# Context of a gated attention block: head-major regrouping by transfers instead of TensorE transposes, denominators inverted as one block

### What is the reference?

```python
B, S, D, H, M, E, K = (4, 256, 256, 16, 2, 8, 2)   # S is not used: 512 tokens come in
KD = D // H
...
mha_probs = jax.nn.softmax(jnp.mean(n1, axis=1) @ mha_rw + mha_rb, axis=-1)
q = jnp.einsum('btd,mdhk->mbhtk', n1, mha_wq) + mha_bq[:, None, :, None, :]
kk = jnp.einsum('btd,mdhk->mbhtk', n1, mha_wk) + mha_bk[:, None, :, None, :]
v = jnp.einsum('btd,mdhk->mbhtk', n1, mha_wv) + mha_bv[:, None, :, None, :]
scores = jnp.einsum('mbhtk,mbhsk->mbhts', q, kk) / jnp.sqrt(jnp.float32(KD))
attn = jax.nn.softmax(scores, axis=-1)
ctx = jnp.einsum('mbhts,mbhsk->mbthk', attn, v)
mha_out = jnp.einsum('mbthk,mhkd->mbtd', ctx, mha_wo) + mha_bo[:, None, None, :]
x = x + jnp.einsum('mbtd,bm->btd', mha_out, mha_probs)
...   # layer norm, two of eight experts
```

### Which lines change?

- The turns of C (L1393), the divide into CN (L1033 to L1036) and the turns of CN (L1401) go. Instead SyncE's queue sends each round's C: one transfer takes the four rows of denominators to a block DEN (8 rows of 256), four take the 16 channels of each head to their place in ctxT. The moves of rounds 0 to 2 stand behind the stacking of rounds 5 to 7, the others behind all stacking and the load of the next x.
- The denominators of four rounds are inverted in one instruction on 64 partitions by 256 (once at step 46, once after the last step), spread by eight transfers (four on SyncE's queue, four on ScalarE's), each row to 16 partitions, and ctxT is scaled by one instruction (first side, step 58) or two (second side).
- Channels of ctxT are in another order, so MWO is loaded in it; the value bias goes through MWO once, at the start, into mbo_row.
- The output product goes over k outermost, the first two k before the second side is scaled.
- At the first step of a round, the two blocks of scores for row maxima come ahead of the wait for the transferred maxima.
- The load of the MLP weights stands behind the spreads.

```diff
@@
+        def spread(eng, b, side, before, tiles):
+            eng.wait_ge(den_inverted.sem, den_inverted.at(b, side + 1))
+            if side:
+                eng.wait_ge(ctxT_made.sem, ctxT_made.at(b, 1))
+            elif before is not None:
+                eng.wait_ge(stored.sem, stored.at(before, 2 * 16))
+            width = T // CHUNKS
+            for j in tiles:
+                for c in range(CHUNKS):
+                    row0 = SIDE + NJ * CHUNKS * ROUNDS_OF_SIDE * side + CHUNKS * j + c
+                    src = DEN[row0:row0 + NJ * CHUNKS * (ROUNDS_OF_SIDE - 1) + 1:NJ * CHUNKS, :]
+                    src = src.rearrange("p (a t) -> p a t", a=1).broadcast_to((ROUNDS_OF_SIDE, KD, width))
+                    dst = den_inv[SIDE * (j // 2):SIDE * (j // 2) + SIDE, j % 2, c * width:(c + 1) * width]
+                    eng.dma_start(dst, src).then_inc(den_spread[j % 2].sem, 16)
...
@@ SyncE
+            def move_context(b, r):
+
+                sp.wait_ge(c_copied.sem, c_copied.at(b, r + 1))
+                side, n, q = r // ROUNDS_OF_SIDE, r % ROUNDS_OF_SIDE, r % 2
+                row0 = SIDE + NJ * CHUNKS * r
+                sp.dma_start(DEN[row0:row0 + NJ * CHUNKS, :], C[KD:KD + QUAD * (NJ - 1) + 1:QUAD, q, :]).then_inc(c_moved[q].sem, 16)
+                for j in range(NJ):
+                    at0 = SIDE * (j // 2) + KD * n
+                    sp.dma_start(ctxT[at0:at0 + KD, 2 * side + j % 2, :], C[QUAD * j:QUAD * j + KD, q, :]).then_inc(c_moved[q].sem, 16)
...
+                    if r >= 5:
+                        move_context(b, r - 5)
...
                     load_x(after)
-
+                for r in range(HT - 5, HT):
+                    move_context(b, r)
+                    if r == ROUNDS_OF_SIDE:
+                        spread(sp, b, 0, before, (0, 1))
+                spread(sp, b, 1, before, (0, 1))
+                if after is not None:
                     sp.wait_ge(scored.sem, scored.at(b, 2 * STEPS))
                     load_mlp(after)
...
@@ ScalarE
                         if r >= 3:
-                            act.wait_ge(c_turned.sem, c_turned.at(b, r - 2))
+                            act.wait_ge(c_moved[(r - 1) % 2].sem, c_moved[(r - 1) % 2].at(b, 5 * 16 * ((r - 3) // 2 + 1)))
                         act.activation(C[:, (r - 1) % 2, :], PS[:, 6, :], ACT.Copy).then_inc(c_copied.sem, 1)
+                    if s == INVERT_STEP + 4:
+                        spread(act, b, 0, before, (2, 3))
...
                     exp_kq(after)
+                spread(act, b, 1, before, (2, 3))
+                if after is not None:
                     copy_ek(after)
...
@@ VectorE
+                def invert(side):
+
+                    for q in range(2):
+                        dve.wait_ge(c_moved[q].sem, c_moved[q].at(b, 5 * 16 * ROUNDS_OF_SIDE // 2 * (side + 1)))
+                    n = NJ * CHUNKS * ROUNDS_OF_SIDE
+                    rows = DEN[SIDE + n * side:SIDE + n * side + n, :]
+                    nc.vector.reciprocal(rows, rows).then_inc(den_inverted.sem, 1)
...
-                    r = s // PER_ROUND - 2
-                    if s % PER_ROUND == 0 and 0 <= r < HT:
...
-                        dve.wait_ge(c_turned.sem, c_turned.at(b, r + 1))
-                        linked(nc.vector.reciprocal(denom[:, :, :], ct[:, :, :, KD]))
...
-                        nc.vector.tensor_tensor(cn, ct[:, :, :, 0:KD], dn, ALU.mult).then_inc(cn_made.sem, 1)
...
+                    if s == INVERT_STEP:
+                        for m in range(M):
+                            nc.vector.tensor_copy(mix_col[SIDE * m:SIDE * m + SIDE, :], mprob[SIDE * m:SIDE * m + SIDE, m:m + 1])
+                        invert(0)
+                    if s == SCALE_STEP:
+                        for q in range(2):
+                            dve.wait_ge(den_spread[q].sem, den_spread[q].at(b, 2 * CHUNKS * 16))
+                        nc.vector.scalar_tensor_tensor(ctxT[:, 0:2, :], ctxT[:, 0:2, :], mix_col[:, 0:1], den_inv[:, :, :],
+                                                       ALU.mult, ALU.mult).then_inc(ctxT_made.sem, 1)
+
+                invert(1)
+                for q in range(2):
+                    dve.wait_ge(den_spread[q].sem, den_spread[q].at(b, 2 * 2 * CHUNKS * 16))
+                    nc.vector.scalar_tensor_tensor(ctxT[:, 2 + q, :], ctxT[:, 2 + q, :], mix_col[:, 0:1], den_inv[:, q, :],
+                                                   ALU.mult, ALU.mult).then_inc(ctxT_made.sem, 1)
...
@@ TensorE
                 if before is None:
-                    spin(SPIN_BANK, SPINS["ff"])
...
+                    for m in range(M):
+                        side = slice(SIDE * m, SIDE * m + SIDE)
+                        for k in range(NJ):
+                            a = pe.matmul(PS[:, MIX_BANK + m, 0:D], COLS[side, COL["mbv"] + k:COL["mbv"] + k + 1].broadcast_to((SIDE, P)),
+                                          MWO[side, k, :], start=(k == 0), stop=(k == NJ - 1))
+                    a.then_inc(bias_mixed, 1)
...
-                    if 0 <= s < STEPS and s % PER_ROUND == 0:
-                        pe.wait_ge(max_stacked[r % 2].sem, max_stacked[r % 2].at(b, 16 * (r // 2 + 1)))
                     if s >= 2 and s % 2 == 0:
                         value_product((s - 2) // NJ - 1, (s - 2) % NJ // 2)
+                    opens = 0 <= s < STEPS and s % PER_ROUND == 0
+                    if opens:
+                        for half in range(2):
+                            if m < STEPS:
+                                score_for_max(m, half)
+                        pe.wait_ge(max_stacked[r % 2].sem, max_stacked[r % 2].at(b, 16 * (r // 2 + 1)))
...
-                        for t in range(NT):
-                            a = pe.transpose(PS[:, 7, t * P:(t + 1) * P], C[:, (r - 1) % 2, t * P:(t + 1) * P], ident[:, :])
-                        a.then_inc(c_turned.sem, 1)
...
-                pe.wait_ge(cn_made.sem, cn_made.at(b, HT))
-                for j in range(NJ):
-                    for t in range(NT):
-                        a = pe.transpose(PS[:, 4 + j, t * P:(t + 1) * P], CN[:, t, j * P:(j + 1) * P], ident[:, :])
-                    a.then_inc(cn_turned.sem, 1)
                 if after is not None:
                     pe.wait_ge(ekT_made.sem, ekT_made.at(after, ND))
-                    pe.wait_ge(q_exp_made.sem, q_exp_made.at(after, ND))
-                for h in range(2):
-
-                    for j in range(NJ):
...
+                for k in range(NJ):
+                    if k != 1:
+                        pe.wait_ge(ctxT_made.sem, ctxT_made.at(b, max(k, 1)))
+                    for t in range(NT):
+                        if after is not None and k == 0 and t == 2:
+                            pe.wait_ge(q_exp_made.sem, q_exp_made.at(after, ND))
+                        a = pe.matmul(PS[:, t, 0:D], ctxT[:, k, t * P:(t + 1) * P], MWO[:, k, :],
+                                      start=(k == 0), stop=(k == NJ - 1))
+                        if k == NJ - 1 and t % 2:
+                            a.then_inc(mo_done.sem, 1)
```

More of the change, by code:

```diff
@@ L61 @@
 GROUP_SHIFT = (0, 0, 4, 4)
+SIDE = P // 2
+ROUNDS_OF_SIDE = HT // 2
+CHUNKS = 2
+INVERT_STEP, SCALE_STEP = 46, 58
+MIX_BANK = 6
 HALF_TILES = (slice(0, 2), slice(2, 4))
@@ L72 @@
 SPIN_BANK, LAST_SPIN_BANK = 6, 5
-SPINS = {"start": 5, "keys": 1, "y": 1, "ln1": 3, "ff": 2, "ln2": 2, "sums": 2, "weights": 4}
+SPINS = {"start": 5, "keys": 1, "y": 1, "ln1": 3, "ln2": 2, "sums": 2, "weights": 4}
 QK_BANKS = (2, 3, 4, 5, 6, 7, 3, 4)
@@ L83 @@
 NCOLS = sum(n for _, n in VECTORS)
-DVE_LINKS = 45
+DVE_LINKS = 37
 FRONT_LINKS = 10
@@ L177, in build @@
         sum_wide = at("sum_wide", rm, [P, ND, P])
-        denom = sb("denom", [P, NT, NJ])
+        DEN = at("DEN", rm, [P, T // CHUNKS])
+        mix_col = sb("mix_col", [P, 1])
         xs = sb("xs", [P, NT, D])
@@ L185, in build @@
         nat = at("nat", rn, [P, NT, D])
-        CN = at("CN", rn, [P, NT, NJ * P])
-        X12 = sb("X12", [P, NT, D])
+        ctxT = at("ctxT", rn, [P, NJ, T])
+        rx = region(NT * D * 4)
+        X12 = at("X12", rx, [P, NT, D])
+        den_inv = at("den_inv", rx, [P, 2, T])
         ra = region(4 * NJ * T * 4)
@@ L227, in build @@
         EW2 = [at("EW2a", rc, [P, NF, D]), at("EW2b", rn + 4096, [P, NF, D])]
-        ctxT = at("ctxT", ra + 16384, [P, NJ, T])
         POS = at("POS", rb, [P, NT, T])
@@ L337, in build @@
         c_copied = count("c_copied", HT)
[L338 to L341, removed]
+        c_moved = [count(f"c_moved{q}", 5 * 16 * HT // 2) for q in range(2)]
+        den_inverted = count("den_inverted", 2)
+        den_spread = [count(f"den_spread{q}", 2 * 2 * CHUNKS * 16) for q in range(2)]
+        ctxT_made = count("ctxT_made", 3)
+        bias_mixed = sem("bias_mixed")
+        bias_added = sem("bias_added")
         mo_done = count("mo_done", 2)
@@ L393, in load_vectors @@
```

(60 more changed lines are left out.)

### What does the profiler show before the change?

How to read it: one execution, slowest core, us unless ns; L and a number is a source line. 1 busy time by engine, 2 the same in 40 slices (tenths; PEclk the granted TensorE clock), 3 DMA queues, 4 the chain that set the end, 5 groups by cost and what they waited for, 6 DMA issues and landing times.

```text
span 959.7 us, 12655 instructions
## 1 busy us (share of the span) xinstructions
PE 910.2 (95%) x4129; PEld 538.2 (56%) x4129; DVE 629.1 (66%) x1277; ACT 416.7 (43%) x789; POOL 104.7 (11%) x108
## 2 busy tenths in 40 slices
PE   8998899999999989999899999999999998999988
PEld 4756445446757545544876644554676754555445
DVE  6767888864735688883662688886473568888231
ACT  3012277672321256766221237677231135777520
POOL 5311000000321000000420100000032100000000
PEclk9999999999999999999999999999999999999999
DMA  7301687502200587802020269850220057870020
GB/s 242 75 1 30 101 109 94 89 2 88 88 1 1 100 105 107 110 25 89 14 78 1 48 96 114 99 90 3 88 88 0 1 97 98 116 88 3 2 88 22
DMA packets 45472, 64.62 MB, mean 67 GB/s; under 512 B 9910, under 2 KB 33884, under 8 KB 45148
## 3 DMA queue, kind: packets, MB, share of 16 engines
q1 hardware_dynamic: 43800, 63.22, 37.4%
q10 hardware_dynamic: 1412, 0.53, 0.2%
q0 software_dynamic: 192, 0.01, 0.0%
HBM read 25.40 MB, written 2.10 MB: 29 GB/s over the span
## 4 chain that ended last, share of the span: by engine, by line
PE 73%; DVE 10%; DMA 6%; issue 5%; ACT 4%; SPq 2%; POOL 0%; DVEq 0%; ACTq 0%
PE PS L1106 33%; PE PS L1340 11%; PE PS L1300 10%; PE PS L1316 9%; DMA QS<-max_rows 4%; DVE neg_max L980 4%; PE PS L1412 3%; SPq L443 2%; ACT PROB L733 2%; DMA KS<-k_parts 1%; PE PS L1393 1%; PE PS L1154 1%; PE PS L1196 1%; PE PS L1193 1%; PE PS L1194 1%
## 5 line engine op out<-in xcount | busy, mean ns | idle before, releaser
L980 DVE TENSOR_REDUCE neg_max<-PS 128x1 f32<-128x512 f32 x512 | 321.4, 680 | 49.6 <-PE PS L1300 46.4
L733 ACT ACTIVATE PROB<-PS 128x512 f32<-128x512 f32 x512 | 272.2, 601 | 112.2 <-PE PS L1316 111.1
L1300 PE MATMUL PS<-KS,QS 96*128 96x512 f32 x384 | 175.5, 473 | 8.0 <-DMA KS<-k_parts 4.4
L1316 PE MATMUL PS<-QS,KS 98*128 98x512 f32 x384 | 151.8, 402 | 0.8 <-ACT PROB L733 0.8
L1340 PE MATMUL PS<-PROB,V 128*17 128x512 f32 x1024 | 133.9, 598 | 6.2 <-DMA QS<-max_rows 5.4
L1300 PEld LDWEIGHTS PS<-KS,QS 96*128 96x128 f32 x384 | 71.7, 188 | 105.2 <-DVE neg_max L980 80.0
L535 POOL TENSOR_TENSOR rstd<-var_eps,minus_half 128x2 f32<-128x2 f32 (+1 forms) x40 | 32.1, 803 | 661.8 <-DVE var_eps L810 661.8
L1316 PEld LDWEIGHTS PS<-QS,KS 98*128 98x128 f32 x384 | 72.2, 190 | 18.0 <-ACT PROB L733 8.8
L628 ACT ACTIVATE geluT<-PS 128x512 f32<-128x512 f32 x32 | 19.1, 597 | 104.8 <-PE PS L1106 104.8
L1106 PE MATMUL PS<-actT,W 128*128 128x512 f32 x128 | 56.0, 595 | 1.1 <-ACT actT L665 1.1
L1106 PE MATMUL PS<-W,hT 128*128 128x256 f32 x256 | 56.0, 379 | 0.9 <-DVE hT L923 0.9
(11 more groups left out here) (165 smaller groups left out, 1192.4 us busy)
## 6 DMA issues: line engine op xcount, KB each, us to landing
W<-in_L_xattn_w SPq DMA_DIRECT2D x8, 1024.0 KB, 7.5
QS<-q_parts SPq DMA_DIRECT2D x64, 128.0 KB, 4.6
KS<-k_parts SPq DMA_DIRECT2D x64, 128.0 KB, 4.7
QS<-q_parts SPq DMA_DIRECT2D x64, 64.0 KB, 2.3
KS<-k_parts SPq DMA_DIRECT2D x64, 64.0 KB, 2.3
QS_lent<-q_parts SPq DMA_DIRECT2D x32, 128.0 KB, 4.9
KS_lent<-k_parts SPq DMA_DIRECT2D x32, 128.0 KB, 4.9
x_in<-in_x SPq DMA_DIRECT2D x4, 512.0 KB, 3.5
```

What stands on the lines that cost most here:

```text
L733: act.activation(PROB[:, blk % 2, s % NJ, half, :], PS[:, SCORE_BANK + u % SCORE_BANKS, :], ACT.Exp, scale=KD ** -0.5).then_inc(exped.sem, 1)
L980: nc.vector.tensor_reduce(neg_max[:, g % 2, c:c + 1], PS[:, n % MAX_BANKS, :], AX.X, ALU.max, negate=True).then_inc(max_red.sem, 1)
L1300: pe.matmul(PS[:, n % MAX_BANKS, :], QS[slot][0:ROW_MAX, j, t * P:(t + 1) * P], KS[slot][0:ROW_MAX, j, :], start=True, stop=True).then_inc ...
L1316: pe.matmul(PS[:, SCORE_BANK + u % SCORE_BANKS, :], KS[slot][0:ROWS, j, st * P:(st + 1) * P], QS[slot][0:ROWS, j, :], start=True, stop=Tru ...
```

### How long did it take before?

| | before |
|---|---|
| median of 3 runs | 962.84 us (960.22 to 964.96) |
| the profiled execution | 961.44 us, span 959.7 us |
| granted TensorE clock, mean | 0.998 of full |
| PE busy | 910.2 us (95%) |
| PEld busy | 538.2 us (56%) |
| DVE busy | 629.1 us (66%) |
| ACT busy | 416.7 us (43%) |
| chain that ended last, by engine | PE 73%, DVE 10%, DMA 6%, issue 5%, ACT 4%, SPq 2% |

### What did the forecast say?

TensorE was taken to bound the attention rounds, closely followed by VectorE. Terms of -14.1 (turns of C), -5 (wait for maxima) and +11 (end-of-batch chain) gave -8, so 955 us; range 938 to 968 us.

### Did it help?

Run time went up by 2.6%.

The kernel after took 988.89 us (median of 4 runs, 986.53 to 990.54) against 963.9 us before (four runs; the 962.84 us further up is of the first three): a ratio of 1.0255, 95% interval 1.0224 to 1.0286. It is slower by 25 us. The profiled execution has a span of 986.6 us (959.7 before) and a mean granted clock of 0.981 (0.998 before). PE is busy 908.7 us, 92% of the span. (The block inverse works on 32 partitions; the text on the change has 64 by mistake. Its time is that of 256 columns all the same.)

The account below looks back on a forecast made before the run.

Parts of the forecast that it names:

- the length of the chain behind the last round: End of each batch: 14.2 to 17.0 us instead of 12.7; with 0.7 more, taken at 2.8, four batches lose 11 us.
- the 5.0 to 6.4 of the sum: Moves of C at the batch's end: five issues, 3.0 us, and a landing of 2 to 3.4 us.
- the spread: Transfers between block inverse and scaling at the batch's end: four issues, 2.4 us, and a landing of 2 to 3.4 us.
- The clock: End of the batch, in the strongest way to the other side: TensorE's clock lowered after some 6 us idle.
- the adverse case: Late maxima, 3.4 us final landings, TensorE idle some 6 us, clock lowered: 25 us back instead of 11, 969 us; slower had 0.25.
- 14.1 us for the turns of C: Attention rounds: removing the turns of C saves TensorE 0.44 us a round, 14.1 us over 32 rounds.
- The saved wait for the transferred maxima: Attention rounds: this wait stops TensorE 6.2 us in all; two blocks of scores ahead of it remove about 5 us.
- stacking delayed by the moves: Same queue: moves of rounds 0 to 2 delay stacking transfers of rounds 6 and 7 by 3 us each; maxima arrive late.
- The 0.7 us per batch forecast behind the output product: Ahead of the normalization: about 0.7 us more, as both halves of the output product now end together.

### Why was the prediction wrong?

**Main cause.** The kernel takes 988.9 us instead of 963.9 because the denominators of the last four rounds pass a serial chain at the end of each batch, and TensorE runs out of other work before it ends: moves of C out of four quadrants, an inverse on VectorE, eight transfers that spread the inverses, a scaling. The output product's second half waits for it, with TensorE idle for 5.3, 5.6, 5.7 and 9.3 us in the four batches. From the last copy of C to the end of the output product they take 72.0 us where 46.5 were enough, 25.5 us more. With the denominators of those four rounds neither inverted nor spread, and all else as in the change, the kernel took 954.4 us (one execution), 34 less than the change and 9 less than before; the stretch fell to 40.9 us.

**Step that failed first: the length of the chain behind the last round.** The prediction set the output product's end 2.1 us later per batch, added 0.7 behind it, and took 11 us for four batches. Its own pieces gave 1.5 to 4.3 us, so that 2.1 lies in their lower half, for no stated reason; their middle would have been some 14 us in all. Measured were 25.5 us in that stretch and 3.9 in what follows the output product. In the first batch the copy took 0.61 us, the inverse 1.76 and the scaling 0.76, as forecast. The moves took 4.4 us from the first issue to the last landing, less than the 5.0 to 6.4 of the sum. What stood behind the last scaling was a quarter of the output product (the sum calls its 1.7 us a half), and took 2.0 to 3.1 us. The term mis-sized is the spread. It was taken as four issues and a landing, 4.4 to 5.8 us, from a small transfer that landed 3.4 us after its issue. From its first issue to the last half that could be scaled it took 8.4 us in the first batch (229.04 to 237.44), of which 6.12 were behind the start of the last issue. In the last batch, where no weights are loaded at that time, it was 7.6 us. In the first, the 2 MB of MLP weights are issued at 232.14, right behind the spreads, and the DMA engines are then busy 100% of the time at 332 GB/s. So the weight load may explain some 0.8 us, by this comparison, and most of the length is the spread's own.

**Why the spread is long, as far as the trace shows.** In the last batch its 512 packets of 1 KB, 48 ns each, run from 929.1 to 935.0 us. On average 4.1 of them are under way at a time, and the 16 DMA engines are busy 26% of the stretch from 929.0 to 932.0 us. Each of the eight transfers ends with four completion writes (packets of 4 bytes), where each move of 16 partitions ends with sixteen; the spread's source is four rows, read 16 times. 512 packets of 48 ns, four at a time, are 6.1 us. So the landing went by the number of packets shared by some four engines, and the prediction had priced it as one small transfer. That the four source rows set the number of engines is inferred; no run with another shape was made. The Trainium skill, "DMA: Bandwidth & Descriptors", section "Anatomy of one DMA — SWDGE (gpsimd) path", puts a fixed cost of about 2 us on a transfer that GpSimd issues. The moves of C, issued by SyncE, agree with it at 1.95 us from the start of the last issue; the spreads, at 6.12, do not.

**The clock was named as part of the adverse case, and it is a small part of the loss.** After 5.6 us of idle TensorE in the second batch the granted clock of the next 6.5 us was 0.57 of 2.4 GHz on average, and the last products slowed down. With idle products in the wait the clock was 1.00 through the same work, and that batch's stretch was 1.0 us shorter, of 6.7 lost. By the times behind the last scaling, 2.0 to 3.1 us in the change and 2.0 to 2.2 with the clock kept up, the clock has an estimated 2.4 of the 25.5 us. The kernel with idle products took 988.3 us, no less than without, as in the last batch they stood in the way themselves and cost 3 us.

**Step that failed next: 14.1 us for the turns of C.** The chain of waits showed 0.44 us of turns in a round, and the prediction multiplied it by 32. But leaving turns and divides out of all rounds but the last, in the kernel before and with nothing in their place, gave 4.5 us. Part of what TensorE saved became waiting for the row maxima that a transfer brings: that wait grew from 5.4 to 9.4 us, and some rounds stayed at 13.3 to 13.6 us. A later round, without maxima, took 11.4 us with and without turns. With two blocks of scores moved ahead of that wait as well, the rounds with maxima came to 12.3 to 12.5 us and the kernel to 953.0 us. The two parts together gave 14.9 us in the rounds, where the prediction added 14.1 and 5 to 19. How the 14.9 us divide between them is open, as moving the scores ahead was not run alone.

**A term that was left out: the inverse in the middle of the rounds.** The prediction counted the inverse at the end of a batch, but not the one of the first four rounds. It stands on VectorE between row maxima, for which TensorE waits. It lengthened one round from 12.3 to 14.4 us; with all denominators left out the rounds of the four batches take 482.3 us instead of 490.4. Against the kernel with the first four rounds' denominators alone, 486.7 us, it is 4.4 us. So 4 to 8 of the 14.9 us are spent again, some 3 more are missing even with no denominators at all, and 4 remain in the change. Putting that inverse behind the last maxima did not help (990.9 us): the rounds gained 1.4 us in the last batch, and lost 1.4 to 2.3 in the others, where it delayed the next batch's preparation on VectorE and TensorE waited for that.

**What held.** The saved wait for the transferred maxima is real: in the value products it fell from 6.2 us to nothing. The adverse case had the right place, transfers at the end of the batch with TensorE idle for 6 us (measured 5.3 to 9.3), and nearly the size: it put 25 us there, where 25.5 and 3.9 behind them came. But it kept the full 19 us of gain, of which 4 came, so its 969 us was too low as well. Its other half, stacking delayed by the moves, did not come: waits of TensorE for the stacked keys were 5.3 us in all against 4.4 before. The 0.7 us per batch forecast behind the output product were 0.5 to 0.7 in the first three batches, and 2.2 in the last.

**What stays open.** The 3 us in the rounds beside the inverse were not taken apart, nor the 2.2 us behind the last output product.

### What carries over to other kernels?

A row-to-many spread by transfers at the end of a stage is a chain of issue, landing, compute, issue, landing, and each link must be priced by its own packets and not by another transfer's landing; if nothing independent fills it, the engine that it frees just waits. A transpose's share of a chain of waits is not what its removal gives: look for the wait that ends next (here a transfer of maxima that takes 4 us), and remove the two together. An instruction moved off one engine's path is not free on another whose results that engine waits for: an inverse of 1.74 us lengthened its round by 2.0 us in each batch.

### What did the hardware show that was not expected?

Eight transfers on two queues, each written from 4 rows of 1 KB to 64 partitions (64 KB), were complete only 7.6 to 8.5 us after the first issue, where four moves of 32 KB and one of 8 KB on one queue took 4.4 us. They left the DMA engines three quarters idle, at 82 GB/s, with nothing else to move. Two windows of the last batch show it (the last two numbers are DMA share and GB/s, the one before them the granted clock):

```profile
929.00:932.00 3.00, 0.00 (x0) 0.00 (x0) 0.00 (x0) 0.00 (x0) 0.00 (x0) 0.50 0.26 82
932.00:935.40 3.40, 1.56 (x4) 1.29 (x5) 0.75 (x1) 0.00 (x0) 0.00 (x0) 0.50 0.23 82
```

TensorE idled there for 9.3 us, up to 933.84. The granted clock was 0.50, the 1.2 GHz level, through both windows, and 0.68 on average over the 5.4 us of products behind the idle time. In the first batch, after 5.3 us of idle TensorE, it was back at 1.00 in the stretch from 240.3 us on.
